# Output projection of an attention and spiking-FFN layer: fp32 passes replaced by fp16 parts from the third sequence on

### What is the reference?

```python
q, k, v = (einsum('blh,dh->bdl', u, W) + b for W, b in ...)
k = causal_conv(k, k_kernel) + k_D * k            # by FFT, 512 taps
y = causal_conv(k * v, ssm_kernel) + D * (k * v)
y = swapaxes(y * q, 1, 2)
x = layernorm(u + y @ Wo.T + bo)
h = square(relu(x @ W_fc.T))                      # 1024 wide
f = h @ W_proj.T
for 5 steps:                                      # spikes: mem = 0.9 mem + f - reset
    count spikes of mem over 1.0
out = layernorm(x + count / 5)
```

### What does the change do?

From the third sequence on, y is scaled by a power of two, split into an fp16 high part (ACT, two passes: scale in place, then round) and remainder (POOL, one subtraction), turned as fp16 (16 transposes for 8), and projected with fp16 parts of `wo` in three products; the first sum multiplies by the inverse scale. The scale needs the maximum of |y|, which DVE takes group by group behind `times_q` (`y_max`), and that of `wo`; both cross the partitions by two small PE transposes. On DVE at the seam the remainder of the up-projection weight moves behind the first sequence's sums, the remainder of the down-projection weight behind `split_x(0, 0)`, and `wo`'s remainder follows. On POOL `root(0, 0)` moves ahead of `gather(2, 0)`.

```diff
 ACT
+            def split_y(i, r):
+                act.wait_ge(y_seq_ready, i)
+                nc.scalar.activation(y_seq[:, r], y_seq[:, r], ACT.Copy, scale=w_scale[:, sY:sY + 1]).then_inc(y_scaled, 1)
+                act.wait_ge(y_scaled, i - 1)
+                nc.scalar.activation(y16[:, 0], y_seq[:, r], ACT.Copy).then_inc(y_hi, 1)
...
                     norm(1, i - 1, 1 - r)
+                if not (isinstance(i, int) and i + 3 >= B):
+                    split_y(i + 3, 1 - r)
...
             x_turn(0, 0)
+            act.wait_ge(scales4, 1)
+            split_y(2, 0)
+            nc.scalar.activation(wo16[:, 0], wo, ACT.Copy, scale=w_scale[:, sO:sO + 1]).then_inc(o_hi, 1)
             body(0, 0, 2)
 POOL
+            def split_y(i, r):
+                pool.wait_ge(y_hi, i - 1)
+                nc.gpsimd.tensor_tensor(y16[:, 1], y_seq[:, r], y16[:, 0], ALU.subtract).then_inc(y_lo, 1)
...
             gather(1, 1)
+            root(0, 0)
             gather(2, 0)
-            root(0, 0)
+            split_y(2, 0)
...
                     gather(i + 3, 1 - r)
+                    split_y(i + 3, 1 - r)
 PE, turn_y from i = 2 on
+                for x in range(2):
+                    for j in range(NI):
+                        for t in range(DT):
+                            last = nc.tensor.transpose(PT16[:, x, t, j * P:(j + 1) * P], y16[:, x, j, t * P:(t + 1) * P],
+                                                       ident16[:, :])
 PE, project_out from i = 2 on
+                        for t in range(DT):
+                            for x, w in ((0, 0), (0, 1), (1, 0)):
+                                last = nc.tensor.matmul(o, yT16[:, x, t, j * P:(j + 1) * P], wo16[:, w, t],
+                                                        start=(t == 0 and x == 0 and w == 0), stop=(t == DT - 1 and x == 1))
 PE, seam
             project_out(0)
+            pe.wait_ge(part_max3_done, 1)
+            nc.tensor.transpose(ps[0:2, 6, 0:P], part_max[:, cO:cO + 2], ident[:, :]).then_inc(turned3, 1)
             turn_y(1, 1)
+            pe.wait_ge(spread3, 1)
+            nc.tensor.transpose(ps[:, 7, 0:2], spread_max[0:2, :], ident[0:2, 0:2]).then_inc(all_max3_done, 1)
             project_out(1, range(0, 3))
...
             body(0, 0, 2)
+            pe.wait_ge(o_lo, 1)
 DVE
+            def y_max(n, groups=1):
+                dve.wait_ge(y_ready, n + groups)
+                nc.vector.tensor_reduce(y_maxima[:, n:n + 1], qy[:, n * GC:(n + groups) * GC], AX.X, ALU.max,
+                                        apply_absolute_value=True).then_inc(y_max_done, 1)
...
                     times_q((s - 1) % PAIR, g - 1)
+                if g >= 2:
+                    y_max(g - 2)
                 windows2(g)
...
             last.then_inc(scales3, 1)
-            dve.wait_ge(f_hi, 1)
-            nc.vector.scalar_tensor_tensor(wf16[:, 1], wf_st, w_scale[:, cF:cF + 1], wf16[:, 0],
-                                           ALU.mult, ALU.subtract).then_inc(f_lo, 1)
+            y_max(NG - 2, 2)
+            dve.wait_ge(ld_wo, 32)
+            max_abs(part_max[:, cO:cO + 1], wo)
+            dve.wait_ge(y_max_done, NG - 1)
+            nc.vector.tensor_reduce(part_max[:, cY:cY + 1], y_maxima[:, 0:NG - 1], AX.X, ALU.max).then_inc(part_max3_done, 1)
...
             norm_shift(0, 0)
+            dve.wait_ge(turned3, 1)
+            link(nc.vector.tensor_reduce(scratch[0:2, 9:10], ps[0:2, 6, 0:P], AX.X, ALU.max))
+            nc.vector.tensor_copy(spread_max[0:2, :], scratch[0:2, 9:10].to_broadcast([2, P])).then_inc(spread3, 1)
+            dve.wait_ge(f_hi, 1)
+            nc.vector.scalar_tensor_tensor(wf16[:, 1], wf_st, w_scale[:, cF:cF + 1], wf16[:, 0],
+                                           ALU.mult, ALU.subtract).then_inc(f_lo, 1)
+            dve.wait_ge(all_max3_done, 1)
+            link(nc.vector.tensor_copy(all_max[:, cO:cO + 2], ps[:, 7, 0:2]))
+            pow2(w_scale[:, sO:sO + 2], w_unscale[:, sO:sO + 2], all_max[:, cO:cO + 2], scratch[:, 10:12])
+            nc.vector.tensor_tensor(read_factor[:, 5:6], w_unscale[:, sO:sO + 1], w_unscale[:, sY:sY + 1], ALU.mult
+                                    ).then_inc(scales4, 1)
+            split_x(0, 0)
             dve.wait_ge(f_hi, 2)
             nc.vector.scalar_tensor_tensor(wp16[:, 1], wp_st, w_scale[:, cP:cP + 1], wp16[:, 0],
                                            ALU.mult, ALU.subtract).then_inc(f_lo, 1)
-            split_x(0, 0)
+            dve.wait_ge(o_hi, 1)
+            nc.vector.scalar_tensor_tensor(wo16[:, 1], wo, w_scale[:, sO:sO + 1], wo16[:, 0],
+                                           ALU.mult, ALU.subtract).then_inc(o_lo, 1)
```

More of the change, by code:

```diff
@@ L43 @@
 NST = 11
+cO, cY = 12, 13
+sO, sY = 6, 7
 def spike_thresholds():
@@ L96, in build @@
         ident = sb("ident", [P, P], F32)
-        ident16 = sb("ident16", [P, P], BF16)
+        ident16 = sb("ident16", [P, P], F16)
         part_max = sb("part_max", [P, 16], F32)
@@ L101, in build @@
         u_max = sb("u_max", [P, 1], F32)
+        y_maxima = sb("y_maxima", [P, NG], F32)
         data_max = sb("data_max", [P, 4], F32)
-        w_scale = sb("w_scale", [P, 6], F32)
-        w_unscale = sb("w_unscale", [P, 6], F32)
+        w_scale = sb("w_scale", [P, 8], F32)
+        w_unscale = sb("w_unscale", [P, 8], F32)
         d_scale = sb("d_scale", [P, 3], F32)
@@ L171, in build @@
         relu_h = part(16, F32, "p (r n) -> p r n", r=FT)
-        spike_count = part(2, BF16)
+        spike_count = part(2, F16)
         x2 = part(4, F32, "p (i n) -> p i n", i=NI)
         out_buf = part(8, F32, "p (r i n) -> p r i n", r=2, i=NI)
+        y16 = part(4, F16, "p (a i n) -> p a i n", a=2, i=NI)
+        wo16 = part(2, F16, "p (a t n) -> p a t n", a=2, t=DT)
+        yT16 = yT.rearrange("p t n -> p (t n)").bitcast(F16).rearrange("p (a t n) -> p a t n", a=2, t=DT)
         bn_parts = part(0.25, F32)[:, 0:48].rearrange("p (s i n) -> p s i n", s=2, i=NI)
@@ L186, in build @@
         PT = ps[:, 0:2, :]
+        PT16 = PT.rearrange("p a n -> p (a n)").bitcast(F16).rearrange("p (a t n) -> p a t n", a=2, t=DT)
         PW = ps[:, 2:4, :]
@@ L240, in build @@
         stored = [sem(f"stored{n}") for n in range(2)]
+        y_max_done, part_max3_done, turned3, spread3, all_max3_done, scales4 = (
+            sem(n) for n in ("y_max_done", "part_max3_done", "turned3", "spread3", "all_max3_done", "scales4"))
+        y_scaled, y_hi, y_lo, o_hi, o_lo = (sem(n) for n in ("y_scaled", "y_hi", "y_lo", "o_hi", "o_lo"))
         block = ctx.enter_context(nc.Block())
@@ L775, in turn_y @@
             def turn_y(i, r):
[L776 to L783, removed]
+                if isinstance(i, int) and i < 2:
+                    if i == 0:
+                        pe.wait_ge(y_first_ready, 2)
+                    else:
+                        pe.wait_ge(y_seq_ready, i)
+                    turn(y_seq[:, r], y_turned)
+                    return
+                pe.wait_ge(y_hi, i - 1)
+                pe.wait_ge(y_lo, i - 1)
+                pe.wait_ge(x_lo, i - 1)
+                pe.wait_ge(x_hi, i - 1)
+                for x in range(2):
[3 more added lines that the diff above has]
+                                                       ident16[:, :])
+                last.then_inc(y_turned, 1)
             def project_out(i, parts=range(NI)):
@@ L791, in project_out @@
                 for j in parts:
-                    for t in range(DT):
-                        last = nc.tensor.matmul(PW[:, j // 2, (j % 2) * D:(j % 2 + 1) * D], yT[:, t, j * P:(j + 1) * P],
-                                                wo[:, t], start=(t == 0), stop=(t == DT - 1))
+                    o = PW[:, j // 2, (j % 2) * D:(j % 2 + 1) * D]
+                    if isinstance(i, int) and i < 2:
+                        for t in range(DT):
+                            last = nc.tensor.matmul(o, yT[:, t, j * P:(j + 1) * P], wo[:, t], start=(t == 0), stop=(t == DT - 1))
+                    else:
+                        for t in range(DT):
+                            for x, w in ((0, 0), (0, 1), (1, 0)):
+                                last = nc.tensor.matmul(o, yT16[:, x, t, j * P:(j + 1) * P], wo16[:, w, t],
+                                                        start=(t == 0 and x == 0 and w == 0), stop=(t == DT - 1 and x == 1))
                     if isinstance(i, int) and i == 0:
@@ L1171, in first_sum @@
                     dve.wait_ge(x1_ready, i)
-                nc.vector.tensor_tensor(sum1.rearrange("p i n -> p (i n)"), PW.rearrange("p a n -> p (a n)"),
-                                        u_bo[:, r].rearrange("p i n -> p (i n)"), ALU.add).then_inc(sum1_ready, 1)
+                dst, product, rest = (sum1.rearrange("p i n -> p (i n)"), PW.rearrange("p a n -> p (a n)"),
+                                      u_bo[:, r].rearrange("p i n -> p (i n)"))
+                if isinstance(i, int) and i == 1:
```

(6 more changed lines are left out.)

### Where does the old version spend its time?

The page is one execution under the profiler, slowest core; times in us unless marked ns, Lnnn a source line. Parts: engine busy times, 40 slices in busy tenths (PEclk is TensorE's granted clock), DMA queues, the critical chain, the costliest instruction groups (busy, mean ns, idle before and its releaser), DMA issues.

```text
span 849.7 us, 26950 instructions
## 1 busy us (share of the span) xinstructions
PE 741.8 (87%) x11394; PEld 544.4 (64%) x11394; DVE 702.6 (83%) x1198; ACT 531.7 (63%) x625; POOL 389.1 (46%) x306
## 2 busy tenths in 40 slices
PE   0067977999999999977799999999999999999993
PEld 0066967999999999976455555554555555555441
DVE  6896654778788778888678999999999999999885
ACT  2392755887888788775446555566555665556661
POOL 0341212222322232235268766686667866677641
PEclk9998897999999999987999999999999999999997
DMA  8993776999999998793100111101111011100001
GB/s 336 347 254 103 179 162 150 212 218 229 225 227 219 231 224 175 169 224 108 50 0 2 50 50 50 50 0 49 49 49 38 11 49 49 49 29 21 25 25 50
DMA packets 55368, 100.69 MB, mean 119 GB/s; under 512 B 5664, under 2 KB 41376, under 8 KB 53280
## 3 DMA queue, kind: packets, MB, share of 16 engines
q1 hardware_dynamic: 53952, 97.94, 45.4%
q10 hardware_dynamic: 1376, 2.23, 0.7%
HBM read 89.92 MB, written 27.01 MB: 138 GB/s over the span
## 4 chain that ended last, share of the span: by engine, by line
PE 45%; DVE 25%; POOL 16%; issue 9%; ACT 2%; DMA 2%; SPq 0%; POOLq 0%; DVEq 0%; ACTq 0%
PE ps L696 17%; PE ps L682 15%; POOL arena L629 14%; DVE arena L1196 7%; PE ps L815 6%; PE ps L822 5%; DVE u_maxima L924 2%; DVE arena L1193 2%; DVE arena L1153 2%; PE ps L793 2%; DVE arena L1178 2%; DVE arena L1172 2%; DVE arena L978 1%; DMA arena<-in_wv_n 1%; POOL arena L636 1%
## 5 line engine op out<-in xcount | busy, mean ns | idle before, releaser
L682 PE MATMUL ps<-arena 128*128 128x96 f16 x3072 | 142.1, 210 | 61.8 <-DVE arena L978 49.6
L696 PE MATMUL ps<-arena 128*128 128x64 f16 (+3 forms) x6144 | 174.2, 183 | 18.8 <-issue 10.5
L629 POOL TENSOR_TENSOR arena<-arena 128x512 f16<-128x512 f32 x128 | 178.9, 1429 | 14.9 <-ACT arena L516 14.4
L696 PEld LDWEIGHTS ps<-arena 128*128 128x128 f16 x6144 | 171.8, 98 | 19.9 <-issue 15.8
L682 PEld LDWEIGHTS ps<-arena 128*128 128x128 f16 x3072 | 137.4, 100 | 64.2 <-issue 56.5
L822 PE MATMUL ps<-arena 128*128 128x512 f16 x768 | 173.2, 379 | 2.9 <-POOL arena L629 2.9
L815 PE MATMUL ps<-arena 128*128 128x512 f16 x768 | 170.8, 379 | 2.5 <-DVE arena L1178 1.6
L593 POOL TENSOR_TENSOR arena<-arena 128x512 f16<-128x512 f32 x32 | 40.9, 1279 | 241.2 <-ACT arena L459 241.2
L1185 DVE TENSOR_TENSOR arena<-arena 128x512 f32<-128x512 f32 x128 | 137.7, 1128 | 10.8 <-POOL arena L629 9.0
L512 ACT ACTIVATE arena<-ps,read_factor 128x512 f32<-128x512 f32 x128 | 88.0, 687 | 76.7 <-PE ps L815 59.6
L822 PEld LDWEIGHTS ps<-arena 128*128 128x128 f16 x768 | 74.0, 98 | 90.5 <-POOL arena L629 9.6
(11 more groups left out here) (109 smaller groups left out, 748.3 us busy)
## 6 DMA issues: line engine op xcount, KB each, us to landing
arena<-kpad_dram SPq DMA_DIRECT2D x192, 256.0 KB, 5.7
kpad_dram<-ksplit_dram SPq DMA_DIRECT2D x64, 256.0 KB, 6.1
qy<-in_uT SPq DMA_DIRECT2D x8, 1024.0 KB, 17.1
arena<-in_u SPq DMA_DIRECT2D x16, 512.0 KB, 4.2
out<-arena SPq DMA_DIRECT2D x16, 512.0 KB, 3.0
arena<-in_k SPq DMA_DIRECT2D x2, 512.0 KB, 5.1
ksplit_dram<-arena ACTq DMA_DIRECT2D x2, 512.0 KB, 3.9
arena<-in_wfT SPq DMA_DIRECT2D x1, 1024.0 KB, 8.6
```

Source lines behind the costliest of these rows:

```text
L629: nc.gpsimd.tensor_tensor(h16[:, 1, f], h_square[:, f % 4], h16[:, 0, f], ALU.subtract).then_inc(h_lo, 1)
L682: last = nc.tensor.matmul(o, u16[:, x, t, tok:tok + P], wcur[:, w, t], start=(k == 0), stop=(k == 3 * DT - 1))
L696: last = nc.tensor.matmul(out[:, ch * COL + delta * B:(ch + 1) * COL], taps(c, tp)[:, delta * P:(delta + 1) * P], data[:, xp, ch * COL:ch ...
```

### How long did it take before?

| | before |
|---|---|
| median of 3 runs | 851.9 us (851.12 to 853.2) |
| the profiled execution | 852.12 us, span 849.7 us |
| PE busy | 741.8 us (87%) |
| DVE busy | 702.6 us (83%) |
| ACT busy | 531.7 us (63%) |
| POOL busy | 389.1 us (46%) |

### Did it help?

The kernel now needs 0.71% more time.

The changed kernel takes 857.28 us (median of 5 runs, 856.61 to 861.64) against 851.9 us before (5 runs, 850.44 to 853.3): ratio 1.0071, 95% interval 1.0049 to 1.0092, so about 5.4 us slower. The profiled execution took 856.82 us with a span of 854.5 us.

What follows compares the result with a forecast made beforehand. The prediction took a ring of DVE and POOL, about 26.8 us a sequence, to set the period, with PE close at 26.4. It summed 851.9 + 1.5 (maxima) + 3 (seam) = 856.4, predicting 856 us, range 850 to 862.

Steps and rivals of the forecast that it cites:

- PE's gain counts nothing: Sequence part: the projection takes 0.9 us less of PE in each of 14 sequences, 12 us in all, none counted.
- a ring of DVE and POOL: Sequence part: first sum, statistics, root, eight remainders, spikes, about 26.8 us round without gap, sets the period; PE's work 26.4.
- ACT's and POOL's splits fit into idle time: Sequence part: ACT's two passes of about 1 us and POOL's 2.5 us subtraction fit in POOL's idle 8.06 us.
- 1.5 us for the maxima of y in the convolution loop: Convolutions: 31 maxima of 0.6 us on DVE mostly hide under PE; the last steps, without projections, show some 1.5 us.
- 3 us at the seam: Seam: maxima, second scale's chain and weight remainders on DVE delay the second first sum 4 to 5 us; net 3 us.
- 1.2 us of slack in the ring: Seam: the ring has about 1.2 us of slack against PE, set against the second first sum's later start.
- The other way: Sequence part: ring follows PE, a third of the 12 us arrives, seam costs nothing, 847.5 us; faster was given 0.14.

### Why was the prediction right, and which of its steps missed?

The forecast was 856 us, slower; measured were 857.28 us against 851.9. The main cause: the change takes work from PE where PE does not set the pace, and in exchange lengthens, once, at the seam, what stands ahead of the second first sum on DVE (the addition of `u` to the projection of the second sequence), with which the steady loop of DVE and POOL starts. From the last multiplication by q (`times_q`) to the first spikes it took 47.06 us in place of 41.74. With only the two weight remainders (of the down-projection and of the output projection's weight) moved off that way, the changed kernel took 854.39 us, a ratio of 1.0027 to before in place of 1.0071, and that stretch 43.90 us.

**PE's gain counts nothing: right.** The prediction took 0.9 us off PE in each of 14 sequences, 12 us in all, and put none into the sum, because a ring of DVE and POOL (first sum, statistics, root, eight remainders of h, spikes) closed at 26.8 us without a gap, against 26.4 for PE. The projection became 0.84 us shorter, and the period went from 26.75 to 26.79 us; only the first round, in which PE set the pace before, became shorter, by 0.7 us. With the projection cut to one product of three, 1.7 us more off PE in every sequence, the kernel took 858.67 us and the period was 26.80: of the 1.7 us the profile names 1.5 as new waits of PE. PE was 99% busy in these sequences, and that was no sign that it set the pace; the chain of waits was. The Trainium skill, page "Perfetto Trace Analysis", section "Identifying the Most-Contended Engine", says that the busy share of matmuls is a poor measure of how near TensorE is to its limit. What these traces add concerns the pace: 99.21 us busy in 100, and no gain from either cut.

**ACT's and POOL's splits fit into idle time: right, and only just.** ACT's two new passes take 1.13 and 1.06 us. POOL's subtraction takes 2.13 us and ends 1.58 us before POOL's part of the root can start. With one of five spike thresholds left out in both kernels, which makes the ring 1.5 us shorter, the kernel of before took 846.87 us at 26.37 us a sequence with a chain of waits that is PE alone, and the changed one 845.54 at 26.03: there the chain of waits runs over ACT's normalization and its two new passes to the first relu, for which PE waits. So with DVE and POOL's ring shortened the change was worth 0.34 us a sequence, not 0.84.

**1.5 us for the maxima of y in the convolution loop: not borne out, and not excluded.** DVE took about 6 us more per 100 us there (83.36 against 77.52), but the last multiplication by q started at 392.11 us against 392.36 before, and without the 30 maxima in the loop the kernel took 859.0 us, no less than with them. The prediction charged the last steps, which have no projections, and the path it had in mind is there in one execution: in the changed kernel's trace five maxima of 0.59 us stand on the chain of waits, and the last five steps took 37.74 us against 36.81 before. But in the trace without maxima a DMA transfer stands on the chain in their place, and those steps took 39.04 us; with maxima they took up to 39.24 in other traces, and in one more without them, of the kernel of before with one spike threshold left out, 39.00. So the term was put in without a row that showed DVE to end a wait there, and what was measured is nothing clear of the 2 us by which the end of the convolutions varies.

**3 us at the seam: the mechanism right, the size missed.** On DVE the maxima, the second scale, the split of x and two more weight remainders stand before the second first sum. The prediction had the second first sum 4 to 5 us later and 1.2 us of slack in the ring. It came 6.79 us later (422.32 against 415.53 us), 7.04 counted from the last multiplication by q. The parts, counted in the same way: the split of x started 2.24 us later, the down-projection weight's remainder behind it added 2.26, and that of the output projection's weight 2.54. The last two were foreseen as instructions, but the second has a quarter of the columns of a 2.34 us one and took 2.62 us: POOL's subtraction ran beside it until 421.85 us, and it ended 0.55 us after that. The subtraction took 3.30 us there, and 2.13 with the two remainders moved away. The late split of x was not foreseen: `norm_shift`, a DVE instruction on 128x4 elements that the normalization needs, took 1.85 us in place of 0.16, beside a POOL copy that ended within 0.02 us of it, and PE's second projection, which now waits for the second scale's path behind that instruction, started at 409.87 instead of 407.89. The slack took up 1.7 of the 7.04 us, not 1.2, since the first sequence of before was bound by PE; the first spikes were 5.07 us late and the last ones 4.79. So the term at the seam is about 5 us and not 3.

That the sum came so near is in part luck, because the two sizes err in opposite ways: 1.5 + 3 were forecast, and about 0 + 5 stand in the two traces.

The other way, a ring that follows PE and so lets a third of PE's relief through, was ruled out by the kernel with one product in place of three (858.67 us). Its 847.5 us is 0.4 less than its own numbers give: 851.9 less a third of 12 is 847.9.

What stays open: with the two remainders moved, 2.3 us to the time of before (852.06 us in those runs) remain, and the trace has 2.2 of them between the last multiplication by q and the first spikes. Putting POOL's gather back ahead of the root as well took 1.2 us off the stretch from the last multiplication by q to the first spikes (42.70 against 43.90 us; 41.74 before), but the kernel took 854.22 us with an interval of the ratio from 0.9994 to 1.0039, so this part is read from the trace and not shown in time. How much of the late split of x is due to the stretched `norm_shift`, and how much to the longer list on DVE, was not separated.

### What carries over to other kernels?

Before work is taken from a busy engine, follow the chain of waits round one period of the steady loop: here an engine at 99% had 0.4 us of a 26.8 us round on that chain, and gave nothing back. Where a ring of other engines sets the pace, its start is what counts: here the one-off instructions ahead of the ring's first link were paid for once the slack was used up, so such work belongs into waits that the timeline shows idle (here 3.37 and 3.73 us on DVE), and moving it there gave back 2.9 of the 5.4 us. The order of small DVE instructions against long POOL ones counts too (1.2 us in the trace here), and a swap that frees one can catch another, as it did in this kernel.

### What did the runs show of the hardware?

In these traces two DVE instructions of a few elements took as long as the POOL instruction beside them still had to run. `norm_shift` (128x4, both data inputs in SBUF) took 0.16 us alone and 1.85 us beside a POOL copy, ending at 409.22 us where the copy ended at 409.20; a `tensor_scalar` on 128x3 took 0.17 us alone and 1.58 beside a copy, ending at 400.04 where the copy ended at 400.02. In the ring itself the squares of h (128x512, both inputs in SBUF) took 0.69 us at 421.86 us of the trace of before, with POOL idle for most of it, and 1.14 in the mean from 500 to 800 us, where most stand beside POOL's remainders. Passes that read PSUM were not stretched: four spike passes took 3.11 us with POOL idle (600.64 us before) and 3.11 with POOL at work (621.37). The Trainium skill, page "SBUF — State Buffer", section "Who interferes with whom", describes VectorE and GpSimd as sharing one pair of ports under an exclusive lock that is held for a whole instruction and is wanted by VectorE instructions with two SBUF inputs and by its two-port modes; these rows agree.

ACT showed nothing of the kind: its relu passes, which read PSUM, took 0.69 us with POOL idle (602.97 us before) and with POOL at work (609.89), and its four normalization passes, from SBUF to SBUF, 2.07 us with POOL idle (598.91) and 2.06 with POOL at work (618.32).
